# Gated cross-attention stack: 128-row expert masks, router packs by unit in two transfers, weights fetched and split a stage ahead

## The edit

It has five parts. The masks' products have 128 rows: the choice of each group is copied with the rows of the other groups set to zero, four copies instead of one or two. The packs of the two expert stages are ordered by unit and come in two transfers, of five units and of the remainder; the first two units' activations no longer wait for their masks, and the mask of a unit is waited for where it is multiplied. The weights of the cross attention are fetched during the expert stage before it, and the local attention's weights are fetched and split during the linear attention (first layer) and the first feed-forward part (second layer), one piece at a time on ScalarE, GpSimd and VectorE. The maxima and scales of the quantised stage's weights are found during the context feed-forward part before it. The output leaves in four stores (tokens tiles 0 to 5, 6 to 11, 12 and 13, 14 and 15), each as soon as its tiles are done. To make room, four buffers of the cross attention lie in the memory of its weights.

```diff
+L0F_CUT = 16 + 5 * (C * P + D)
+L1F_CUT = 5 * (2 * C * P + D)
...
-                if i < 2:
-                    return
-                mask(i, ins)
-            def mask(i, ins=None):
+                if i >= 2 and select(u) is not None:
+                    ins = mask(i)
+                ins.then_inc(up_done, 1)
+            def mask(i):
                 g, u = divmod(i, U)
-                which, rows_of = select(u, g)
-                if which is not None:
-                    ins = pe.matmul(net.ps[:, MASK + i % 2, :], sel[rows_of, which, :], route.choice(g),
-                                    start=True, stop=True)
-                ins.then_inc(up_done, 1)
+                return pe.matmul(net.ps[:, MASK + i % 2, :], sel[:, select(u), :], route.choice(g),
+                                 start=True, stop=True)
...
-            up(0)
-            up(1)
+            for i in range(2):
+                up(i)
+                if route is not None and i == route.turn_at:
+                    route.turn(pe)
             if route is not None:
-                route.turn(pe)
                 pe.wait_ge(sel_ready, 1)
-                mask(0)
-                mask(1)
-            if landed is not None:
-                pe.wait_ge(landed, 16)
+                pe.wait_ge(route.choice_ready, 1)
+                for i in range(2):
+                    mask(i).then_inc(mask_done, 1)
+                pe.wait_ge(masks_landed, 16)
+                pe.wait_ge(route.choice_ready, G)
...
+                if landed is not None and (i == 0 or i < U and landed(i) is not landed(i - 1)):
+                    act.wait_ge(landed(i), 16)
...
-            if landed is not None:
-                act.wait_ge(landed, 16)
...
-            if route is not None:
-                act.copy(sel[:], masks).then_inc(sel_ready, 1)
-                route.take_choice(act)
...
+                if beside is not None:
+                    beside(act, "scalar", i + 1)
+                if route is not None and i == route.turn_at:
+                    act.wait_ge(masks_landed, 16)
+                    act.copy(sel[:], masks).then_inc(sel_ready, 1)
+                    route.take_choice(act)
...
+        if fetch:
+            @block.sync
+            def _(sp):
+                for pack in fetch:
+                    pack.fetch(sp)
...
+        for g in range(G):
+            act.activation(self.choiceT[:, g, :], src, ACT.Identity, scale=self.row_group[:, g:g + 1])\
+                .then_inc(self.choice_ready, 1)
+            if g == 0:
+                act.copy(self.pickT[:], src).then_inc(self.init_ready, 1)
...
+                if 2 <= s < 6:
+                    lw.scalar(act, s - 2)
...
+                if 4 <= s < 8:
+                    lw.gpsimd(pool, s - 4)
...
+                if 3 <= s < 7:
+                    lw.vector(v, s - 3)
...
+    def largest(self, v, k):
+        if k == 0:
+            v.wait_ge(self.w.landed, 16)
+        v.tensor_reduce(self.amax[:, k:k + 1], self.flat(k), AX.X, ALU.max, apply_absolute_value=True)\
+            .then_inc(self.largest_ready, 1)
+    def over_partitions(self, pool):
+        for k in range(3):
+            pool.wait_ge(self.largest_ready, k + 1)
+            pool.partition_all_reduce(self.gsc[:, k:k + 1], self.amax[:, k:k + 1], P,
+                                      bass.bass_isa.ReduceOp.max).then_inc(self.over_ready, 1)
+    def scales(self, v):
+        v.wait_ge(self.over_ready, 3)
+        v.reciprocal(self.gsc[:, 0:3], self.gsc[:, 0:3]).then_inc(self.inverted, 1)
+        v.wait_ge(self.inverted, 1)
+        v.tensor_scalar(self.gsc[:, 0:3], self.gsc[:, 0:3], FP8_MAX * FP4_MAX, None, ALU.mult)
+STORES = [(0, 6), (6, 12), (12, 14), (14, 16)]
...
-                if p == 0:
-                    for k in range(3):
-                        pool.wait_ge(amax_ready, k + 1)
-                        pool.partition_all_reduce(gsc[:, k:k + 1], amax[:, k:k + 1], P,
-                                                  bass.bass_isa.ReduceOp.max).then_inc(amax_all, 1)
...
-                alternate(scales(p) if p < PAIRS else (), weight_maxima() if p == 0 else values(p - 1))
+                alternate(scales(p) if p < PAIRS else (), values(p - 1) if p > 0 else ())
...
-                    v.wait_ge(amax_all, 4)
-                    do(v.reciprocal(gsc[:, 0:3], gsc[:, 0:3]))
-                    do(v.tensor_scalar(gsc[:, 0:3], gsc[:, 0:3], FP8_MAX * FP4_MAX, None, ALU.mult))
-                    prepare(slice(0, 3))
...
+        @block.sync
+        def _(sp):
+            for a, b in STORES:
+                sp.wait_ge(y_taken, b)
+                sp.dma_start(out[:, a:b, :], x[:, a:b, :]).then_inc(stored, 16)
...
-            w = Weights(net, ctx, "L1x")
...
+    def scalar(self, act, n):
+        if n == 0:
+            act.wait_ge(self.pack.landed, 16)
+        if n < 3:
+            ins = act.copy(self.part(self.qkv[0], n).bitcast(F32R), self.part(self.pack("wqkv"), n))
+        else:
+            ins = act.copy(self.out[0][:].bitcast(F32R), self.pack("wo"))
+        ins.then_inc(self.qkv_upper, 1)
+    def gpsimd(self, pool, n):
+        pool.wait_ge(self.qkv_upper, n + 1)
+        if n < 3:
+            rest(pool, self.part(self.qkv[1], n), self.part(self.pack("wqkv"), n), self.part(self.qkv[0], n))
+        else:
+            rest(pool, self.out[1][:], self.pack("wo"), self.out[0][:])
+    def vector(self, v, n):
+        if n == 0:
+            v.wait_ge(self.rot.landed, 16)
+        at = divmod(n, 2)
+        v.tensor_tensor(self.tab[:, at[0], at[1]], self.tab[:, at[0], at[1]],
+                        self.rot("gains")[:, n, :].unsqueeze(1).broadcast_to([P, WIN, LD]), ALU.mult)
...
-    lw.split(net)
...
+    def fetch(self, sp):
+        at = self.cut or 0
+        if at:
+            sp.dma_start(self.memory[:, 0:at], self.dram[:, 0:at]).then_inc(self.first, 16)
+        sp.dma_start(self.memory[:, at:], self.dram[:, at:]).then_inc(self.landed, 16)
...
+                         landed=lambda u: w.first if u < 5 else w.landed, fetch=[wx])
         net.reclaim()
-        cross_attention(net, x, cross_factor[:])
+        cross_attention(net, x, cross_factor[:], wx)
...
+                    with nc.Block() as block:
+                        @block.sync
+                        def _(sp):
+                            for pack in (w, lw.pack, lw.rot):
+                                pack.fetch(sp)
+                    layer_norm(net, x, xT)
+                    w.need()
+                    linear_attention(net, xT, x, w, tg[:, 2:3], lw)
+                lw.pack_scope.close()
...
+                def split_weights(engine, name, i):
+                    at = {"scalar": 4, "vector": 8, "gpsimd": 7}[name]
+                    if i >= at and (i - at) % 3 == 0 and i < at + 12:
+                        parts_of = {"scalar": lw.scalar, "vector": lw.vector, "gpsimd": lw.gpsimd}
+                        parts_of[name](engine, (i - at) // 3)
...
-                    w = Weights(net, ffn, "L2f0")
-                    lw.pack.load()
-                    lw.rot.load()
-                    local_ffn(net, y, w)
+                    w = Weights(net, ffn, "L2f0", load=False)
+                    with nc.Block() as block:
+                        @block.sync
+                        def _(sp):
+                            for pack in (w, lw.pack, lw.rot):
+                                pack.fetch(sp)
+                    local_ffn(net, y, w, beside=split_weights)
...
+            def weight_scales(engine, name, i):
+                if name == "vector" and i in (4, 6, 8):
+                    scales.largest(engine, i // 2 - 2)
+                if name == "gpsimd" and i == 8:
+                    scales.over_partitions(engine)
+                if name == "vector" and i == 8:
+                    scales.scales(engine)
...
-                sp.dma_start(out, x[:]).then_inc(stored, 16)
-                sp.wait_ge(stored, 16)
+                sp.wait_ge(stored, 16 * len(STORES))
```

More of the change, by code:

```diff
@@ L209, in feed_forward @@
 def feed_forward(net, xT, y, units, func, gate, down, value=None, gbias=None, vbias=None, select=None,
-                 route=None, init=None, scale=None, rows=False, then=None, landed=None, masks=None):
+                 route=None, init=None, scale=None, rows=False, then=None, beside=None, landed=None, masks=None, masks_landed=None, fetch=()):
     nc = net.nc
@@ L408, in hidden @@
                 v.wait_ge(act_done, i + 1)
[L409 removed]
+                masked = route is not None and select(u) is not None
                 if value is not None:
@@ L467, with __init__ @@
 class RouteTop1:
-    def __init__(self, net, ctx, xT, wg, bg, rank):
+    turn_at = 0
+    def __init__(self, net, ctx, xT, wg, bg, rank, row_group):
         E = 8
+        self.row_group = row_group
         self.net, self.xT, self.wg, self.bg, self.rank = net, xT, wg, bg, rank
@@ L546, with __init__ @@
 class RouteTop4:
```

(75 more changed lines are left out.)

97 lines of the change are left out of this document (51 added, 46 removed).

## The computation

```python
x = x + tanh(g_xattn[0]) * L0_xattn(layernorm(x), ctx)       # joint attention over x and 154 context tokens
x = x + tanh(g_ffn[0])   * L0_ffn(layernorm(x))              # 8 experts of 256, top 1
x = x + tanh(g_xattn[1]) * L1_xattn(layernorm(x), ctx)       # cross attention
x = x + tanh(g_ffn[1])   * L1_ffn(layernorm(x))              # 16 experts of 128, top 4, and 2 shared
x = x + tanh(g_xattn[2]) * L2_xattn(layernorm(x), ctx)       # linear attention
x = x + tanh(g_ffn[2])   * L2_ffn(layernorm(x))              # two layers of local attention and a gated feed-forward part
x = x + tanh(g_xattn[3]) * L3_xattn(layernorm(x), ctx, ctx)  # a feed-forward part whose weights are the context
x = x + tanh(g_ffn[3])   * L3_ffn(layernorm(x))              # feed-forward part quantised to 4 bits, block scales in 8 bits
...
# in L3_ffn, for each of the three weights and for the inputs:
s_w = 448.0 * 6.0 / max(abs(w))
sc = clip(max(abs(block of 16)) / 6.0 * s_w, 0, 448).astype(float8_e4m3fn)
```

## The kernel as it stood

| what | value |
|---|---|
| time, median of 3 runs | 2709.77 us (2703.93 to 2713.39) |
| the profiled execution | 2706.77 us, span 2705.0 us |
| busy share of TensorE, VectorE, ScalarE, GpSimd | 83%, 67%, 51%, 40% |
| weight transfer of L0f, L1f, L1x, L2a, from issue to landing | 14.9, 21.4, 12.9, 11.3 us |
| copy of a weight quarter to its upper part, ScalarE, in the local attention | about 1 us |
| its rest on GpSimd, one quarter | 2.8 us |
| maximum over one weight of the quantised stage, VectorE | 2.20 us, three of them |
| store of the output, 2048 KB | 6.3 us from issue to landing |

### Profiler output for the unedited kernel

How to read it: one execution, slowest core, us unless ns; L and a number is a source line. 1 busy time by engine, 2 the same in 40 slices (tenths; PEclk the granted TensorE clock), 3 DMA queues, 4 the chain that set the end, 5 groups by cost and what they waited for, 6 DMA issues and landing times. The chain is left out here.

```text
span 2705.0 us, 43103 instructions
## 1 busy us (share of the span) xinstructions
PE 2249.9 (83%) x15530; PEld 1605.4 (59%) x15536; DVE 1813.3 (67%) x3908; ACT 1380.9 (51%) x3183; POOL 1070.4 (40%) x1121
## 2 busy tenths in 40 slices
PE   6899999979987999779999877877897887885254
PEld 5344344457765666558777656767776766773122
DVE  6888888556655555566565567676658676557796
ACT  4588888634434544333333224655434655323697
POOL 1322232024434433145555245453435463432554
PEclk9799999879998999889999898999898988897586
DMA  4344444010001000020000010001000000001000
GB/s 101 37 50 48 49 50 48 10 73 1 1 9 57 1 1 1 16 106 1 1 1 1 28 53 1 2 1 54 35 1 1 1 1 36 1 1 55 0 1 32
DMA packets 13457, 65.31 MB, mean 24 GB/s; under 512 B 4928, under 2 KB 5440, under 8 KB 11584
## 3 DMA queue, kind: packets, MB, share of 16 engines
q0 software_dynamic: 8064, 18.19, 5.8%
q1 hardware_dynamic: 5184, 44.38, 4.7%
HBM read 39.41 MB, written 2.10 MB: 15 GB/s over the span
## 5 line engine op out<-in xcount | busy, mean ns | idle before, releaser
L2706 ACT ACTIVATE probs<-psum 128x512 f32<-128x512 f32 (+1 forms) x640 | 344.3, 601 | 110.2 <-PE psum L2643 93.7
L2745 DVE TENSOR_REDUCE max_parts<-psum 128x1 f32<-128x512 f32 x512 | 314.4, 674 | 47.8 <-PE psum L2591 47.7
L194 PE MATMUL psum<-x_upper,weights_upper 128*128 128x512 f32 (+2 forms) x624 | 255.9, 410 | 38.9 <-POOL weights_rest L206 24.7
L194 PE MATMUL psum<-x_rest,weights_upper 128*128 128x512 f32 (+2 forms) x624 | 253.1, 406 | 0.0
L194 PE MATMUL psum<-x_upper,weights_rest 128*128 128x512 f32 (+2 forms) x624 | 250.5, 401 | 0.0
L2643 PE MATMUL psum<-q_stack,k_stack 50*128 50x512 f32 (+1 forms) x640 | 244.0, 464 | 0.3 <-ACT probs L2706 0.3
L206 POOL TENSOR_TENSOR weights_rest<-L1f,weights_upper 128x256 fp32r<-128x256 f32 x216 | 177.1, 848 | 167.7 <-ACT weights_upper L334 167.7
L194 PE MATMUL psum<-weights_upper,hidden_upper 128*128 128x256 f32 (+2 forms) x768 | 233.1, 303 | 3.0 <-DVE x_tok L387 1.7
L194 PE MATMUL psum<-weights_upper,hidden_rest 128*128 128x256 f32 (+2 forms) x768 | 217.8, 284 | 0.0
L194 PE MATMUL psum<-weights_rest,hidden_upper 128*128 128x256 f32 (+2 forms) x768 | 217.8, 284 | 0.0
L2653 PE MATMUL psum<-probs,v_tok 128*17 128x256 f32 (+1 forms) x2560 | 203.9, 402 | 0.2 <-ACT probs L2706 0.2
(11 more groups left out here) (473 smaller groups left out, 6070.1 us busy)
## 6 DMA issues: line engine op xcount, KB each, us to landing
k_stack<-k_parts POOLq DMA_DIRECT2D x56, 147.2 KB, 3.8
L1f<-in_L1f SPq DMA_DIRECT2D x1, 7936.0 KB, 21.4
L0f<-in_L0f SPq DMA_DIRECT2D x1, 4744.0 KB, 14.9
L2f<-in_L2f SPq DMA_DIRECT2D x2, 2268.0 KB, 8.8
L1x<-in_L1x SPq DMA_DIRECT2D x1, 4226.0 KB, 12.9
k_stack<-k_parts POOLq DMA_DIRECT2D x56, 73.6 KB, 4.1
L2a<-in_L2a SPq DMA_DIRECT2D x2, 2048.0 KB, 11.3
q_stack<-q_parts POOLq DMA_DIRECT2D x56, 64.0 KB, 3.3
```

The costliest lines, as they stand in the source:

```text
L194: ins = pe.matmul(out, lhsT(a).bitcast(F32R), rhs(b).bitcast(F32R), start=start and n == 0, stop=stop and n == len(PASSES) - 1, skip_group ...
L2706: act.activation(pb[0:m, n % NPB, (1 - e) * 512:(2 - e) * 512], net.ps[0:m, ST + (2 * n + e) % NS, :], ACT.Exp, scale=HD ** -0.5)\
L2745: ins = v.tensor_reduce(mx3[:, u % 2, a + 4 * e, k:k + 1], src, AX.X, ALU.max)
```

## On the chip

New time over old: 0.9695, so faster.

The changed kernel takes 2621.12 us (median of 4 runs, 2616.88 to 2633.71) against 2706.85 us (median of 4 runs, 2700.54 to 2713.39). The ratio is 0.9695 with a 95% interval from 0.9666 to 0.9723, which is 82 us less; the medians differ by 86 us. The forecast was 2644 us with a range from 2620 to 2674 us: the time lies in it, at its lower end.

What follows compares the result with a forecast made beforehand. TensorE was taken to bound both expert stages, where its start distances count; elsewhere borders where it idles. Gains 20 + 9 + 7 + 11 + 7 + 8 + 4 = 66 us gave 2644 us, range 2620 to 2674 us.

Steps and rivals of the forecast that it cites:

- masks: Both expert stages: 0.18 us lost in gaps around each of 128 32-row masks, 23 us, counted as 20 us.
- cross attention's early weights: Start of the cross attention: xT waited 9.59 us for weights, which now land a stage earlier; 9 us gained.
- first local attention's early weights and split: Layer 1 border: of a 21.8 us wait the layer norm stays and splits crowd the linear attention; 7 us gained.
- second local attention's early split: Layer 2 border: a 12.0 us wait behind the split block hides in a feed-forward part with idle engines; 11 us.
- first router's earlier weights: First expert stage: earlier weights, table load and activations gain 3 us.
- second router's earlier weights: Second expert stage, where routing on VectorE ends last: earlier weights, table load and activations gain 4 us.
- maxima moved, and the store: Quantised stage: maxima moved to the context feed-forward part, 8 us net; last output store only an eighth, 4 us.
- doubt about the element type: Masks in the expert stages: if the element type, changing at the same places, causes the gaps, nothing comes back.
- The forecast's reading: Masks in the expert stages: a weight load over fewer rows isn't hidden behind the running matmul; no separate size.
- strongest way to the other side: Masks keep gaps; moved splits, maxima and four scaled copies cost what borders give: about 2715 us; chance of slower 0.02.

## Afterwards

### Why the prediction was right, and where its terms were off

The forecast was a gain of 66 us from seven terms, and 82 us came. The direction and the places were right: gaps around the masks, waits at the borders, the maxima in the quantised stage, the last store. The main cause is the masks: with their rows alone cut back, the two expert stages became 33 us longer. The sizes of several terms were wrong, in both directions, so that the sum came as near as it did is in part luck:

| term | forecast, us | measured, us |
|---|---|---|
| masks | 20 | 33 |
| cross attention's early weights | 9 | 4 to 7 |
| first local attention's early weights and split | 7 | 12 |
| second local attention's early split | 11 | 2 |
| first router's earlier weights | 3 | 10, of it some 7 by the clock |
| second router's earlier weights | 4 | 0 to 1 |
| maxima moved, and the store | 8 + 4 | 7 + 6 |

The masks' rows, the splits of both layers and the maxima were put back one at a time; the cross attention's and the routers' early weights were not, and their figures are differences of stages.

**The masks are the largest single cause, and were sized too small.** The forecast took 0.18 us for each of 128 masks, 23 us, cut to 20 us for a doubt on the cause. With nothing but the masks' matmuls cut back to 32 and 64 rows, the two expert stages became 15.7 and 17.7 us longer, 33 us together, and the kernel some 29 us slower by the ratios to the kernel before. The step that failed is where the forecast stopped to read: it compared the distance from the matmul before the mask to the mask (0.33 us) and from the mask to its successor (0.31 us) with 0.23 us, and left out that the successor, a matmul of 256 columns, itself took 0.22 us to the next one, where its like take 0.12 us. The distance from mask to mask has all three: 3.32 us with 32 rows, 3.05 us with 128 rows, 0.27 us each. The doubt about the element type is settled: with 16-bit masks in both kernels the gaps come and go with the rows alone.

The forecast's reading, that the weight load of a mask with fewer rows isn't hidden behind the running matmul, fits the traces: a 32-row mask and its load began 0.32 us after the matmul before them, a 128-row mask 0.23 us after; the matmul after a 32-row mask began with its own weight load, 0.23 us after the mask's load had ended, while behind a 128-row mask that load began at 655.44 us, together with the mask. The change of the row count seems to be what costs, and not the small count: in the feed-forward parts behind the local attentions, matmuls of 42 rows follow one another 0.12 us apart, as full ones do, and only the first behind a 128-row one and its successor come late, by 0.09 and 0.10 us. No run tried it on the masks. Timeline of the changed kernel there:

```profile
1966.47 0.28 PE L196 MATMUL psum<-weights_rest,hidden_upper 128*128 128x256 f32 x1
1966.59 0.28 PE L196 MATMUL psum<-weights_upper,hidden_rest 128*128 128x256 f32 x1
1966.80 0.38 PE L196 MATMUL psum<-weights_upper,hidden_upper 42*128 42x256 f32 x1
1967.02 0.28 PE L196 MATMUL psum<-weights_rest,hidden_upper 42*128 42x256 f32 x1
1967.14 0.28 PE L196 MATMUL psum<-weights_upper,hidden_rest 42*128 42x256 f32 x1
```

The Trainium skill, on the page "TensorE: Matmul & The Clock Gate", section "Step-by-step: what each phase is for", says that the next weights are loaded during the running matmul when the row groups don't conflict or the background buffer takes them, and that the row count doesn't matter to the load's timing; here the load itself was 0.09 to 0.10 us at both widths, as the page says, but whether it was hidden did depend on the rows.

**The first local attention's weights were sized too small, too.** The forecast counted 7 us, 12 us of removed wait less 5 us for work crowded into a nearly full linear attention. That charge did not appear: the linear attention took 92.0 us with the split and 92.7 us before. With the split put back in its own block the first local attention took 12.0 us longer. The step that failed read the fullest stretch of the stage as the whole of it: GpSimd was busy for 14.07 of 15 us from 1558.4 us before the change, some 39 us after the stage's opening, but its subtractions of 2.4 us each started from 62 us after the opening, where it had been busy for 8.29 of 15 us.

**The second router gained next to nothing, where 4 us were forecast.** The router's part on VectorE, the routing, chooses each token's experts. With the masks' rows cut back, but the earlier weights kept, the second expert stage took 373.2 us, its length before; and of its gain of 17.7 us with full rows, 16.8 us lie between the third mask and the last. The forecast let the earlier weights move TensorE and ScalarE forward and kept VectorE's routing at its length. But the earlier weights also started GpSimd's subtractions, beside the routing: six sums of scores took 4.30 us in place of 1.17 us, and the routing 21.3 us in place of 16.8 us. It ended 33.7 us after the stage's opening, against 29.8 us before, and TensorE waited 13.08 us for it. With GpSimd held back until the routing's end the sums took 1.19 us and the routing 14.2 us. The Trainium skill, on the page "SBUF — State Buffer", section "Who interferes with whom", says that a VectorE instruction with two inputs from SBUF contends with a GpSimd instruction that reads SBUF; this trace agrees, with 1.19 us against 4.30 us for the sums, which have two such inputs. No kernel had both early weights and an undisturbed routing, so what the router could have gained is not shown.

**The first router gained more than the 3 us forecast, most of it by the clock.** With the masks' rows cut back the first expert stage took 243.2 us against 253.5 us before, 10 us less. The first mask came 20.1 us after the stage's opening in place of 22.9 us, about the 3 us forecast. Most of the other 7 us is the clock, of which 1.00 is 2.4 GHz and 0.50 is 1.2 GHz, and a value between is a stretch with some of both. In the 15 us from about 24 us after the stage's start it was 0.54 before, so nearly all at 1.2 GHz, and the unit in it took 9.37 us from mask to mask where its like took 5.11 us; it was 1.00 in the changed kernel and in the one with the rows cut back, and 0.68 in two other kernels in which this stage was not touched and which took 231.6 and 231.7 us instead of 227.5 us. So some 4 us come or go with the clock in one and the same stage, which the forecast didn't have and which is luck. What decides on it stays open: in the 15 us ahead TensorE was busy for 9.02 us before, for 9.33 to 9.67 us where 1.00 followed, and for 9.63 and 9.88 us where 0.68 followed. The windows of that stretch, before, in the changed kernel and in one of the two others (columns: us of the window, busy us and number of instructions of TensorE, its weight loads, VectorE, ScalarE and GpSimd, granted clock, DMA share, GB/s):

```profile
580.00:595.00 15.00, 12.68 (x35) 8.99 (x35) 6.69 (x9) 4.63 (x10) 4.85 (x6) 0.54 0.00 1
```

```profile
587.20:602.20 15.00, 15.00 (x90) 12.36 (x90) 8.97 (x14) 5.85 (x13) 7.15 (x10) 1.00 0.01 2
```

```profile
575.00:590.00 15.00, 15.00 (x63) 12.10 (x64) 5.10 (x10) 4.21 (x9) 3.08 (x4) 0.68 0.00 1
```

**The quantised stage and the store came out about as forecast, 13 us in place of 12 us.** The forecast had 8 us net for the maxima and 4 us for the store. With the maxima put back the stages were 6.9 us longer: 10.8 us in the quantised stage less 3.9 us that the context part no longer pays. The size was right, but the rows were read wrongly: the forecast put the maxima into the 17.8 us between the two pairs of ratios, while the three of 2.20 us ran from 2494.55 to 2501.54 us, ahead of the first pair; between the pairs lay the reduction over partitions, 5.61 us until it began and 1.06 us long. Before the change the first pair started 17.7 us after the stage's opening and the second 17.8 us later; after it these are 12.7 and 10.1 us. Beyond that, the last stage stayed 6.3 us shorter than before with the maxima back in it. From the end of the last write of the stream to the end of the span it was 7.0 us with one store and 2.5 us with four. In the changed stage two products with two inputs took 1.20 and 1.90 us beside a GpSimd multiplication, where they had taken 0.16 and 0.08 us; this is some 2.9 us of the chain and fits the same contention, though no run moved these products alone.

**The cross attention gained less than the 9 us forecast.** Its ScalarE waited 9.59 us for weights and now 0.95 us, and the first product of the context started 12.7 us after the layer norm's opening instead of 21.0 us. Still the stage was only some 4 us shorter in three profiles with the early weights and 5.8 to 7.2 us in three others. The code of the stage is the same in all six. In those with 4 us a lead over before of 7.2 us at the first query pair had shrunk to 6.4 us some 60 us after the opening, where the granted clock from 50 to 60 us was 0.66 (0.83 in the others), and to 4.6 us at the last write. What took the remainder was not tried.

**The second local attention gives 6.6 us back, each time.** The forecast had 11 us for its early split, in a feed-forward part with idle engines. The border gave nearly that: with the split back in its own block the feed-forward part ahead took 9.6 us longer. But the attention behind it took 256.6 us before and 262.8 to 263.4 us in all kernels with the early split, and 261.2 us with the split in its own block, so that of the 8.8 us gained at the border against before 2.2 us are left. The step that failed took the attention's own length as given. Its work is the same, and the granted clock differs. In the 12.0 us wait of before the clock had fallen to 1.2 GHz 10.7 us ahead of the first transpose (at 2035.6 us) and rose again 3.0 us behind it; in the changed kernel the wait was 3.0 us, the clock fell 1.3 us ahead of the transpose (at 1971.4 us) and rose 9.0 us behind. So the slow stretch, which the longer wait had hidden, now lies on work: the first 10 us had 0.85 before, 0.82 with the split in its own block (a wait of 12.6 us) and 0.54 to 0.57 otherwise. This fits the 2 us by which the split's own block shortens the attention. In the 30 us that begin 50 us after the start the clock was 0.82 before, 0.66 in the changed kernel and 0.69 with the split in its own block, and the lag behind before grows from 2.0 us to 4.7 us about there, then to 6.2 us between 150 and 200 us after the start. These 4 to 5 us don't hang on the early split, they have one trace of before against them, and their cause stays open.

The windows of TensorE, with the same columns, before in the first fence, changed in the second, with the split in its own block in the third:

```profile
2024.90:2038.60 13.70, 2.95 (x14) 2.98 (x15) 10.26 (x11) 5.18 (x7) 5.16 (x2) 0.50 0.00 0
2035.70:2045.70 10.00, 8.49 (x39) 7.40 (x40) 3.83 (x7) 4.14 (x7) 0.00 (x0) 0.85 0.00 0
2085.70:2115.70 30.00, 22.68 (x229) 19.79 (x228) 19.49 (x83) 22.56 (x72) 14.48 (x8) 0.82 0.00 1
```

```profile
1970.10:1980.40 10.30, 7.46 (x25) 6.35 (x26) 2.86 (x6) 2.35 (x4) 0.00 (x0) 0.50 0.00 0
1971.50:1981.50 10.00, 8.51 (x30) 7.16 (x31) 2.84 (x6) 2.46 (x5) 0.00 (x0) 0.55 0.00 0
2021.50:2051.50 30.00, 22.44 (x180) 19.86 (x182) 15.87 (x66) 18.49 (x58) 13.01 (x8) 0.66 0.00 1
```

```profile
1989.80:1999.80 10.00, 8.48 (x37) 7.32 (x38) 3.60 (x7) 3.81 (x6) 0.00 (x0) 0.82 0.00 0
2039.80:2069.80 30.00, 23.20 (x207) 20.46 (x206) 16.94 (x73) 19.69 (x63) 13.13 (x7) 0.69 0.00 1
```

In the first 10 us TensorE shows the same busy time before and after, but 30 matmuls fit where 39 did, and 180 where 229 did in the 30 us.

The strongest way to the other side, that the masks keep their gaps and the moved work costs what the borders give, fell on both counts: the gaps closed, and the moved splits cost the linear attention nothing measurable and the moved maxima 3.9 us.

### What to carry to other kernels

To size a gap in a dense engine, take the whole period of the loop, from one occurrence of the odd instruction to the next, and compare it with the sum of its parts at their usual distance; the distances just before and after it miss what the neighbours lose. Work that is moved from a border into a pipelined stage is to be charged by the waits it would lengthen there, and not by busy shares; the splits, small pieces between an engine's other work, cost nothing measurable here, the maxima on a busy VectorE 3.9 us. A wait that is removed can have hidden a stretch at the lower clock, which then lies on work. And an earlier transfer also starts the work that hangs on it: look at what that work will run beside, GpSimd beside VectorE above all.

### What the runs showed of the hardware

- A matmul with 32 rows between full-width ones costs TensorE 0.27 us more than one with 128 rows of the same columns and type (3.32 us against 3.05 us for a unit), one with 64 rows 0.29 us (4.694 us against 4.407 us, median distance of the second expert stage's masks), though they multiply less. Matmuls of 42 rows behind one another start 0.12 us apart, as those of 128 rows do; where the count changes from 128 to 42, the first starts after 0.21 us and the next after 0.22 us.
- Six sums of two SBUF operands on VectorE took 1.19 us alone and 4.30 us beside GpSimd subtractions; two products of two columns and one took 0.16 and 0.08 us, and 1.20 and 1.90 us beside a GpSimd multiplication.
- A shorter wait of TensorE ahead of a stage moved a stretch at 1.2 GHz onto work. Before, TensorE stood for 12.0 us, and 3.0 us of the slow stretch lay behind the wait (granted clock 0.85 in the first 10 us); in the changed kernel it stood for 3.0 us, and 9.0 us lay behind (0.55).
